# ScalarE's function tables loaded by hand in a one-core kernel of a state-space scan and a mixture of experts

## The edit

ScalarE's tables are loaded by explicit instructions, and with them the compiler puts in none of its own. A set that holds both the exponential and the logarithm is loaded at the start, after every SiLU of xs, and after the pair of the gate's SiLU and the router's SiLU (after the gate's alone in tiles 0 and 1). The SiLU's set is loaded ahead of these SiLUs, and ahead of the experts.

```diff
--- before.py
+++ after.py
@@ -161,6 +161,16 @@
     one = KC * DFF
     return (flat[:, 0:one].rearrange("p (k f) -> p k f", k=KC), flat[:, one:2 * one].rearrange("p (k f) -> p k f", k=KC),
             flat[:, 2 * one:].rearrange("p (k f) -> p k f", k=FC))
+
+
+def exp_and_ln_tables(act):
+
+    act.preload_act_table_set("natural_log_exp_and_others")
+
+
+def silu_tables(act):
+
+    act.preload_act_table_set("silu_and_others")
 
 
 def atleast(eng, sem, value):
@@ -766,11 +776,16 @@
                                 atleast(act, s_wo, 2 * (i - 1))
                             act.copy(gate[:, par, m, :], residual_bank(i, m)).then_inc(s_rese, 1)
                     if t == at_slots["silu_x"]:
+                        silu_tables(act)
                         act.wait_ge(s_free, NU * i + use("xs", DC - 1) + 1)
                         act.activation(xs[:], xs[:], ACT.Silu).then_inc(s_xs, 1)
+                        exp_and_ln_tables(act)
                     if t == at_slots["silu_g"]:
+                        silu_tables(act)
                         act.wait_ge(s_rese, DC * i + DC)
                         act.activation(gate[:, par], gate[:, par], ACT.Silu).then_inc(s_sg, 1)
+                        if isinstance(i, int) and i < 2:
+                            exp_and_ln_tables(act)
                     if t == at_slots["act_bc"]:
                         act.wait_ge(s_pp, NU * i + use("bc") + 1)
                         atleast(act, d_bcs, 16 * i)
@@ -870,8 +885,11 @@
                         act.wait_ge(s_rh, j + 1)
                         act.copy(ht[:, 0, :], po[:]).then_inc(s_raw, 1)
                     if t == POST["silu"]:
+                        if isinstance(j, int) and j >= TILES - 2:
+                            silu_tables(act)
                         act.wait_ge(s_raw, j + 1)
                         act.activation(ht[:, 0, :], ht[:, 0, :], ACT.Silu).then_inc(s_rs, 1)
+                        exp_and_ln_tables(act)
                     if t == POST["act_lg"]:
                         act.wait_ge(s_w2, j + 1)
                         act.copy(ht[0:E, 1, :], po[0:E, :]).then_inc(s_lg, 1)
```

## The program it belongs to

```python
def _forward(x, rms_w, W_in, conv_w, conv_b, W_x, W_dt, A_log, W_out):
    xn = _rmsnorm(x, rms_w)
    xs, res = jnp.split(xn @ W_in, 2, axis=-1)
    ...                                            # causal convolution of 4 taps along the tokens
    xs = silu(xc + conv_b)
    dt, Bm, Cm = split(xs @ W_x)                   # 512, 16, 16
    dt = softplus(dt @ W_dt)
    A = -exp(A_log)
    h_t = exp(A * dt_t) * h_(t-1) + dt_t * B_t * xs_t      # 512 channels x 16 states
    y_t = sum over states of h_t * C_t
    return x + (y * silu(res)) @ W_out

def _ffn(x):
    logits = silu(x @ router_w1) @ router_w2
    weights, tokens = top_k(softmax over tokens(logits), 64)
    out = scatter_add((silu(xe @ w1) * (xe @ w2)) @ w3 * weights)

x = x + layernorm(_forward(layernorm(x)))
x = x + layernorm(_ffn(layernorm(x)))
```

## Baseline

| | |
|---|---|
| median of 3 runs | 2177.12 us (2174.54 to 2179.57) |
| profiled execution, span | 2171.5 us |
| PE busy | 1677.3 us (77%) |
| DVE busy | 1880.0 us (87%) |
| ACT busy | 1411.7 us (65%) |
| POOL busy | 1780.9 us (82%) |
| DVE, ACT, POOL busy in 1035 to 1150 us | 110.77, 85.08, 106.07 us |

### One profiled run, no edit

How to read it: one execution, slowest core, us unless ns; L and a number is a source line. 1 busy time by engine, 2 the same in 40 slices (tenths; PEclk the granted TensorE clock), 3 DMA queues, 4 the chain that set the end, 5 groups by cost and what they waited for, 6 DMA issues and landing times. The chain is left out here.

```text
span 2171.5 us, 23216 instructions
## 1 busy us (share of the span) xinstructions
PE 1677.3 (77%) x5620; PEld 646.2 (30%) x5620; DVE 1880.0 (87%) x2071; ACT 1411.7 (65%) x2547; POOL 1780.9 (82%) x768
## 2 busy tenths in 40 slices
PE   7777879888788879788979787888889795542690
PEld 3222323232232323232323232323223231111690
DVE  2477999999999999999999999999999999998221
ACT  2565676867686867777777768676868686542121
POOL 0275999999998989898989998999989898960556
PEclk9897978889897979798979798988989796656795
DMA  2664367566666575747575666656666657328742
GB/s 92 161 180 91 87 137 154 132 156 144 146 146 156 119 171 113 166 114 160 124 149 137 144 153 132 156 131 147 149 151 141 151 116 175 80 58 279 249 99 63
DMA packets 190853, 304.63 MB, mean 140 GB/s; under 512 B 27632, under 2 KB 87794, under 8 KB 190736
## 3 DMA queue, kind: packets, MB, share of 16 engines
q1 hardware_dynamic: 170208, 240.13, 44.4%
q0 software_dynamic: 19888, 62.32, 15.0%
q10 hardware_dynamic: 640, 1.05, 0.2%
HBM read 77.82 MB, written 39.52 MB: 54 GB/s over the span
## 5 line engine op out<-in xcount | busy, mean ns | idle before, releaser
L1042 DVE TENSOR_TENSOR_SCAN room<-pa,carry,room 128x512 f32<-128x512 f32 x1024 | 1243.2, 1262 | 71.2 <-ACT pa L888 54.0
L1241 POOL TENSOR_TENSOR room<-room 128x2048 f32<-128x2048 f32 x256 | 1162.6, 4551 | 172.7 <-ACT carry L881 172.0
L888 ACT ACTIVATE pa<-room,neg_a 128x512 f32<-128x512 f32 x1024 | 695.3, 688 | 354.0 <-DVE room L1042 339.8
L537 PE MATMUL py<-room,blk 128*32 128x512 f32 x2048 | 338.0, 733 | 152.4 <-DVE gate L1048 92.7
L1028 DVE TENSOR_TENSOR room<-room,pb 128x2048 f32<-128x2048 f32 x192 | 433.7, 2259 | 0.4 <-DMA room<-du 0.4
L1234 POOL TENSOR_TENSOR room<-room,b_rep 128x2048 f32<-128x2048 f32 x64 | 290.3, 4536 | 6.5 <-DVE room L1042 5.2
L601 PE MATMUL pp<-xs,w_dtx 128*128 128x512 f32 x512 | 250.8, 624 | 18.3 <-DVE du L968 12.0
L610 PE MATMUL pb<-bc,sel_b 32*128 32x512 f32 x288 | 203.4, 793 | 68.1 <-DVE room L1028 68.1
L565 PE MATMUL pp<-xsp,w_conv 128*128 128x512 f32 x512 | 242.7, 608 | 6.7 <-ACT xsp L755 6.7
L557 PE MATMUL pp<-xnt,w_in 128*128 128x512 f32 x256 | 170.0, 799 | 71.4 <-ACT xs L762 59.1
L537 PEld LDWEIGHTS py<-room,blk 128*32 128x32 f32 x2048 | 44.7, 117 | 350.0 <-issue 219.2
(11 more groups left out here) (189 smaller groups left out, 1822.3 us busy)
## 6 DMA issues: line engine op xcount, KB each, us to landing
room<-du SPq DMA_DIRECT2D x1016, 128.0 KB, 2.4
du<-du POOLq DMA_DIRECT2D x56, 512.0 KB, 5.5
room<-in_L_ffn_w_dram SPq DMA_DIRECT2D x39, 512.0 KB, 7.2
room<-bc_scratch SPq DMA_DIRECT2D x64, 256.0 KB, 5.0
du<-late POOLq DMA_DIRECT2D x28, 512.0 KB, 6.0
combine_scratch<-zeros SPq DMA_DIRECT2D x16, 520.0 KB, 10.4
xt<-in_L_attn_x_dram SPq DMA_DIRECT2D x16, 512.0 KB, 3.9
b_rep<-bc_scratch SPq DMA_DIRECT2D x64, 128.0 KB, 5.0
```

Source lines behind the costliest of these rows:

```text
L537: mm = pe.matmul(py[32 * j:32 * j + 32, :], blk[:], h[:, quad % 4, j, :], start=(g == 0), stop=(g == 3), tile_position=(0, 32 * j))
L888: act.activation(pa[:, decay_bank(t), :], rep[:, c % 2, t % 4, 0, :], ACT.Exp, scale=neg_a[:, a_column(t):a_column(t) + 1]).then_inc(s_exp, 1)
L1042: v.tensor_tensor_scan(h[:, quad % 4, t % 4, :], pa[:, decay_bank(t), :], bq[:, quad % 2, t % 4, :], carry[:, par, t:t + 1], ALU.mult, ALU ...
L1241: pool.tensor_tensor(h[:, quad % 4], h[:, quad % 4], c_rep[:, par, quad % 4, :].unsqueeze(1).broadcast_to((P, 4, T)), ALU.mult).then_inc(s ...
```

## A guess before measuring

VectorE sets the pace in the middle; ScalarE's savings count only where VectorE, or the first tile's starting chain, waits. 5 + 5.1 + 2.6, about 12.7 us, taken as 12, gave 2165 us, between 2153 and 2173.

## On the chip

The kernel now needs 0.71% less time.

The kernel now takes 2159.18 us (median of 4, 2158.26 to 2162.36) beside 2175.83 us before: 16.65 us less, a ratio of 0.9929 with a 95% interval of 0.9916 to 0.9941. It is faster by more than 0.2%. Measured a second time in another session it stood at 0.9904 of the kernel before (0.9882 to 0.9927), 2160.17 beside 2179.58 us; its four executions there ran from 2154.32 to 2167.28 us, so single executions differ by several microseconds.

What follows compares the result with a forecast made beforehand.

Steps and rivals of the forecast that it cites:

- the middle: Logarithm of tiles 2 to 15: VectorE idles 0.47 us before the next scan, at most 6.6 us in all, counted as 5.
- tile 1: Second tile's 2.89 us wait of VectorE at 174.94 has two loads before it, worth at most 2.57 us.
- the start: First tile, where VectorE waits for ScalarE's softplus chunk by chunk: about 4 x 1.28 = 5.1 us saved.
- the 0.7 us taken off for transfers: Some of the start may be held by transfers, so the sum of about 12.7 us was taken as 12.
- the discount to 5 us: Middle tiles: at most 6.6 us, counted as 5 since a later wait can take some back.
- The rival of the forecast: Scans run into transfers and GpSimd products; 14 tiles each wait 1 us more elsewhere: about 2183 us; chance of slower 0.06.

## Review

### Why the total came near and its terms did not

**The main cause.** The kernel gained 16.65 us because VectorE, which works 111 of 115 us in a middle tile, lost two kinds of waits for ScalarE. Fourteen middle tiles lost one short wait each behind the logarithm: with both loads put back there alone the kernel took 2166.15 us instead of 2159.18. Tiles 0 and 1 lost loads on a chain that VectorE waits for: with those put back alone it took 2166.76 us. With all put back, still by hand, it took 2175.72 us, 0.9991 (0.9980 to 1.0002) of the kernel before. The rest of the 49.2 us that ScalarE saved lay in its own slack.

**The sum.** It was forecast that the time would fall by about 12 us, to 2165 us; it fell by 16.65, to 2159.18 us. The direction and the place of the gain held: the middle's short waits, and the softplus of the first two tiles. All three terms were off in size, the middle and tile 1 too small, the start too large; that these errors partly cancel is luck, and some 3 us of tile 1's came by way of TensorE's clock, which the forecast did not have. As measured the three add up to 15 or 15.6 us; the rest of the 16.65 lies within the spread of the executions. No row ties the 0.7 us taken off for transfers to transfers; what took gain back at the start were, in the rows below, waits for TensorE and GpSimd.

**The middle: 5 us forecast, about 8 measured.** The mechanism was right: of the 2.8 us that two loads take, VectorE feels only what its queue of scans and input products does not cover. A run shows the slack directly: with one load of 1283 ns left at each of the fourteen logarithms, no scan waited behind any of them and the kernel took 2156.65 us, no more than the changed one. With both loads there, in the same session, it took 9.5 us more. Two steps failed. The idle time of a row, 0.47 us, was taken for the cost. The cost is start to start. The scan ahead of the waiting one, in the kernel before:

```profile
1004.91 1.27 DVE L1042 TENSOR_TENSOR_SCAN room<-pa,carry,room 128x512 f32<-128x512 f32 x1
```

The waiting scan began 1.74 us behind it, at 1006.65 us, and four scans in a row now take 4.80 us, the last of them 1.26, so they follow each other every 1.18 us. The difference, 0.56 us, is the 0.47 us of idle time and the overlap with the scan before it, which a wait also takes away. Fourteen such steps are 8 us, not 6.6. And the discount to 5 us, because later waits might take some back, is not seen beyond the spread. The step shows at each tile, while other waits for decays, at the change of tiles, vary from run to run in both directions: of the 8.0 us, 6.4 are left in the two profiles of before and after between the fifth and the last of VectorE's 64 products with the gate, which hold the fourteen logarithms, and 8.5 as a difference of the means of three profiles with both loads and five without.

**The start: 5.1 us forecast, about 3 measured.** Four loads of 1.28 us in tile 0 were counted. The load moved ahead of the first exponential was said to go into idle time behind the SiLU; ScalarE's timeline after shows what it met there:

```profile
54.98 1.91 ACT L781 ACTIVATE xs<-xs 128x2048 f32<-128x2048 f32 x1
56.91 1.28 ACT L168 ACT_TABLE_LOAD   x1
58.20 0.59 ACT L949 COPY w_dtx<-pb 128x512 f32<-128x512 f32 x1
62.58 0.60 ACT L801 ACTIVATE du<-pp 128x512 f32<-128x512 f32 x1 [3.79 <-PE pp L611]
```

and the same before:

```profile
55.54 1.91 ACT L770 ACTIVATE xs<-xs 128x2048 f32<-128x2048 f32 x1
57.35 0.57 ACT L930 COPY w_dtx<-pb 128x512 f32<-128x512 f32 x1
61.71 0.60 ACT L786 ACTIVATE du<-pp 128x512 f32<-128x512 f32 x1 [3.79 <-PE pp L601]
```

The idle time is behind the copy of w_dtx, not ahead of it, and TensorE waits for that copy before the first chunk's product. From the SiLU's start, the copy is 1.41 us later and the product's result 1.43 us. The load was thus moved from one place of the chain to another: from the SiLU to VectorE's first row 8.74 us before, 8.89 after. The two loads behind that, the first logarithm's and the second exponential's, gave 2.81 us (the rows of chunks one and two were 16.19 us apart and are 13.38), the third chunk's stretch 1.57, though two loads stood in it too: TensorE's product for the third chunk waits for VectorE's row of the second (4.58 us before, 1.77 after), and the load ahead of the second logarithm lies behind that row. Of the sum, 1.14 us was lost again between the third chunk's row and the first scan, 0.79 of it because ScalarE now gets to the normalisation of the next tile's tokens before GpSimd has the factors for it:

```profile
86.52 2.07 ACT L745 ACTIVATE xt<-xt,nm,rs 128x256 f32<-128x256 f32 x4 [0.79 <-POOL nm L1197]
...
89.87 3.63 DVE L1061 TENSOR_TENSOR_SCAN room<-pa,carry,room 128x512 f32<-128x512 f32 x3 [1.94 <-ACT pa L906]
```

and the first scan waits 1.94 us where it waited 0.81. The sum from the SiLU's start to the first scan is 3.09 us instead of 5.1. Three waits of one chain can't be priced by their loads alone; the next wait, for another engine, ends the gain.

These 3.09 us are of one pair of profiles. TensorE's products for the first chunk, in this profile of the changed kernel and in a second one of the same kernel:

```profile
58.84 3.70 PE L611 MATMUL pp<-xs,w_dtx 128*128 128x512 f32 x8 [2.46 <-ACT w_dtx L949]
```

```profile
58.67 5.40 PE L611 MATMUL pp<-xs,w_dtx 128*128 128x512 f32 x8 [2.46 <-ACT w_dtx L949]
```

The mean granted clock was 1.00 of full speed in the first (58.80 to 62.60 us) and 0.70 in the second (58.60 to 64.20); 1.00 is the level of 2.4 GHz throughout, 0.70 a mean over both levels, 2.4 and 1.2 GHz. Of the four profiles without tile 0's loads two have the faster products and take 34.89 us from the SiLU to the first scan, two the slower ones and 36.62 and 36.66; the four with these loads take 37.98 to 38.79, all with the faster products. So the gain of the start was between 1.3 and 3.9 us, 2.6 as a difference of the means. The pause ahead of these products is 1.04 us with the loads and 2.46 without; whether the lower clock comes of the longer pause is not shown.

**Tile 1: 2.6 us forecast, 4 to 4.6 measured.** One pair of loads was counted, where one wait of 2.89 us stood. Put back with the rest, that wait returned in full, 2.89 us. But its end alone gave 1.28 us: from the scan ahead of it to the row behind it VectorE took 5.89 us before (170.77 to 176.66) and takes 4.61 (167.67 to 172.28), as part of the wait now stands in the next row. The rest came from waits that the sum left out. VectorE's row for the third chunk waited 2.87 us and waits 1.18, since TensorE's products ahead of it got faster; before and then after, VectorE's row and TensorE's products:

```profile
188.93 0.69 DVE L968 SCALAR_TENSOR_TENSOR du<-pp,du 128x512 f32<-128x512 f32 x1 [2.87 <-ACT du L791]
179.78 5.40 PE L601 MATMUL pp<-xs,w_dtx 128*128 128x512 f32 x8 [3.51 <-DVE du L968]
```

```profile
182.85 0.69 DVE L987 SCALAR_TENSOR_TENSOR du<-pp,du 128x512 f32<-128x512 f32 x1 [1.18 <-ACT du L806]
175.39 3.70 PE L611 MATMUL pp<-xs,w_dtx 128*128 128x512 f32 x8 [2.23 <-DVE du L987]
```

The mean granted clock was 0.70 of full speed from 179.70 to 185.30 us before, and 1.00 from 175.30 to 179.20 after. All three profiles with tile 1's loads have the 5.40 us, all five without them the 3.70. So 1.7 us of the gain go with these loads, by way of TensorE's clock; the pause ahead of the products is shorter without them (2.23 for 3.51 us), but that it sets the clock is not shown.

VectorE's row for the fourth chunk came 10.32 us behind the third's before, and 8.67 us after; ahead of it TensorE's four products took 3.58 and 1.98 us, at a mean granted clock of 0.67 and 0.80 of full speed in the stretch between the rows (columns: us, busy us of PE, PEld, DVE, ACT, POOL, granted clock, DMA share, GB/s), before and then after:

```profile
189.00:199.30 10.30, 9.63 (x19) 2.81 (x20) 6.40 (x6) 3.21 (x7) 4.51 (x1) 0.67 0.58 128
```

```profile
182.90:191.50 8.60, 7.90 (x19) 2.58 (x20) 6.38 (x5) 3.16 (x7) 4.52 (x1) 0.80 0.51 112
```

All four profiles without any early load show 8.67 us here and the three with all of them 10.32; but with tile 0's loads alone put back, so with the loads of tile 1 as changed, these rows stood 10.92 us apart. So these 1.65 us are again TensorE's clock, and tile 1's loads do not decide them. The second logarithm of tile 1, with a pair of loads of its own, gave 0.48 us, where the rows had shown a wait of 0.34. Neither logarithm was put back alone: these shares are read from rows, and part of them is lost again in later waits.

**The rival of the forecast**, that the freed time turns into longer waits elsewhere and the kernel ends at 2183 us, did not come about: between the same two gate products VectorE was idle for 57.5 to 61.2 us in the three profiles with both loads there, and for 49.2 to 55.4 in the five without.

**What a load costs.** From the end of the copy to the start of the logarithm ScalarE needed 1.31 us with a load between, and without it they overlap by 0.09 us: 1.40 us for a load of 1283 ns. The Trainium skill, page "ScalarE: Activation LUTs", section "What ACT_TABLE_LOAD costs", counts about 2.66 us for every switch to a different set, 1283 ns of load and some 1380 ns of drain. This case's trace agrees with the load's 1283 ns and not with the drain: the measured 1.40 us decides. The page's section "Table sets: the hidden batching unit" has the exponential and the logarithm in one set, natural_log_exp_and_others, with one load for both; the trace agrees, no load stands between the two functions after the change.

### What to carry to other kernels

Price a saving on an engine with slack by the wait that it ends on the engine that sets the pace, from start to start and not by the idle time alone, and times the number of tiles: fourteen waits of half a microsecond were worth as much as the whole start. One load per logarithm could have stayed at no cost, two could not; the cost begins where the queue of the other engine runs dry. When an instruction is moved earlier on an in-order engine, look at what stands behind it in the new place: a load moved "into idle time" delayed a copy for which another engine waited.

### What was not expected of the hardware

A table load costs ScalarE 1.40 us here: its own 1283 ns, the 0.09 us by which the two instructions around it overlap without it, and gaps of about 0.03 us, with no drain beside it. The same eight products of TensorE at the start of the same kernel took 3.70 us in one profile and 5.40 in another, at a mean granted clock of 1.00 and 0.70. And the changed kernel's single executions spread from 2154.32 to 2167.28 us in one session, with a mean granted clock of 0.842 in the longest and 0.851 to 0.853 in the others.
